# A routed feed-forward in two rounds, its square roots on ScalarE, its fillers issued by SyncE

## The edit

The sorted rows now lie in one buffer. A first table, made in iterations 58 to 61 from the counts of batches 0 to 5, lists 17 tiles that are already full; their slots run two an iteration in the drain, between the pieces of the last two batches' routing. A second table gives the remaining 22 of the 39 slots. Filler rows are written by SyncE with plain DMAs at the loaded end positions. The deviation is a square root on ScalarE and a reciprocal on VectorE; ScalarE takes three of the four relu blocks and VectorE one; VectorE's statistics of a slot stand one step later in program order. The scatter of a batch inside the attention loop moves one iteration later.

```diff
-ROUNDS = ((0, B),)
-R_SLOTS = [(b1 - b0) * KT + E - 1 for b0, b1 in ROUNDS]
-R_CAP = [(b1 - b0) * N + P for b0, b1 in ROUNDS]
-R_FIRST = [sum(R_SLOTS[:r]) for r in range(len(ROUNDS))]
-SLOTS = sum(R_SLOTS)
+ROUNDS = ((6, 17), (B, TILES + E - 1))
+SLOTS = TILES + E - 1
+R_FIRST = [0] + [upto for b1, upto in ROUNDS[:-1]]
+R_COUNT = [upto - first for first, (b1, upto) in zip(R_FIRST, ROUNDS)]
+CAP = B * N + P
+DUMMY = E * CAP
...
+PER = 2
...
     if len(ROUNDS) == 1 or n < PAIRS:
         return range(0)
     top = R_FIRST[-1] - 2
-    return range(-2, 0) if n == PAIRS else range(min(3 * (n - PAIRS - 1), top), min(3 * (n - PAIRS), top))
+    return range(min(PER * (n - PAIRS) - 2, top), min(PER * (n - PAIRS + 1) - 2, top))
...
-    for r, (b0, b1) in enumerate(ROUNDS):
+    for r, (b1, upto) in enumerate(ROUNDS):
         if b1 < B and kt == 3 and b1 * NP + 10 <= n < b1 * NP + 14:
             return r, n - b1 * NP - 10
         if b1 == B and n in (PAIRS + 9, PAIRS + 10) and kt % 2 == 0:
             return r, 2 * (n - PAIRS - 9) + kt // 2
...
-    rows = [nc.dram_tensor(f"rows{r}", (E * cap + P, ROW), F32, kind="Internal").ap() for r, cap in enumerate(R_CAP)]
+    rows = nc.dram_tensor("rows", (DUMMY + P, ROW), F32, kind="Internal").ap()
...
             sp.wait_ge(r_p, 2)
-            for r in range(len(ROUNDS)):
-                sp.dma_start(rows[r][E * R_CAP[r]:E * R_CAP[r] + P, :], fill[:, :]).then_inc(s_dummy, 16)
+            sp.dma_start(rows[DUMMY:DUMMY + P, :], fill[:, :]).then_inc(s_dummy, 16)
 
             def loads_at(n):
 
                 if len(ROUNDS) == 1 or n < PAIRS - 1:
                     return range(0)
                 top = R_FIRST[-1]
-                return range(0, 2) if n == PAIRS - 1 else range(min(2 + 3 * (n - PAIRS), top), min(5 + 3 * (n - PAIRS), top))
+                first = 2 + PER * (n - PAIRS)
+                return range(0, 2) if n == PAIRS - 1 else range(min(first, top), min(first + PER, top))
 
             def load_slot(t):
                 r = round_of_slot(t)
                 if t == R_FIRST[r]:
-                    b0, b1 = ROUNDS[r]
+                    b1, upto = ROUNDS[r]
+                    if b1 == B:
+                        sp.wait_ge(s_filled, 1)
+                        for e in range(E):
+                            end = sp.value_load(filled[0:1, e:e + 1], min_val=0, max_val=DUMMY - P)
+                            sp.dma_start(rows[bass.ds(end, P), :], fill[:, :]).then_inc(s_fill, 16)
+                        sp.wait_ge(s_fill, 16 * E)
                     sp.wait_ge(s_route, r + 1)
-                    sp.wait_ge(q_scat[r], 16 * KT * (b1 - b0))
-                    sp.wait_ge(s_fill[r], 16 * E)
-                    sp.wait_ge(s_dummy, 16 * len(ROUNDS))
+                    sp.wait_ge(q_scat, 16 * KT * b1)
+                    sp.wait_ge(s_dummy, 16)
                     sp.wait_ge(av_done, PAIRS - 1)
                     sp.wait_ge(pool_sum, 2 * (PAIRS - 1))
-                at_row = sp.value_load(tdest[0:1, t:t + 1], min_val=0, max_val=E * R_CAP[r])
+                at_row = sp.value_load(tdest[0:1, t:t + 1], min_val=0, max_val=DUMMY)
                 sent(sp, t - NR)
-                sp.dma_start(rows_in[:, t % NR, :], rows[r][bass.ds(at_row, P), :]).then_inc(f_rows[t % NR], 16)
+                sp.dma_start(rows_in[:, t % NR, :], rows[bass.ds(at_row, P), :]).then_inc(f_rows[t % NR], 16)
                 e = sp.value_load(texp[0:1, t:t + 1], min_val=0, max_val=E - 1)
...
-                    g.indirect_dma_start(out=rows[round_of(b)], out_offset=bass.IndirectOffsetOnAxis(ap=pos[:, t:t + 1], axis=0),
-                                         in_=pay[:, t, :], in_offset=None).then_inc(q_scat[round_of(b)], 16)
+                    g.indirect_dma_start(out=rows, out_offset=bass.IndirectOffsetOnAxis(ap=pos[:, t:t + 1], axis=0),
+                                         in_=pay[:, t, :], in_offset=None).then_inc(q_scat, 16)
 
             def step(t):
-                w, before = t % NB, (t - 1) % NB
-                if 0 <= t < SLOTS:
-                    pool.wait_ge(f_stat, t + 1)
-                    g.tensor_tensor(frs[:, w, 0:1], fst[:, w, 7:8], eps[:, :], ALU.add).then_inc(f_g, 1)
-                    pool.wait_ge(f_g, t + 1)
-                    g.tensor_tensor(frs[:, w, 0:1], frs[:, w, 0:1], minus_half[:, 0:1], ALU.pow).then_inc(f_rstd, 1)
+                before = (t - 1) % NB
                 if 0 <= t - 1:
                     pool.wait_ge(f_norm, t)
...
-                if q == 1 and 0 <= b - 2 < B:
+                if q == (2 if n < PAIRS else 1) and 0 <= b - 2 < B:
                     scatter(b - 2)
...
-                if fills_at(n):
-                    r, experts = fills_at(n)
-                    pool.wait_ge(s_fpos, r + 1)
-                    for e in experts:
-                        g.indirect_dma_start(out=rows[r], out_offset=bass.IndirectOffsetOnAxis(ap=fpos[:, r, e:e + 1], axis=0),
-                                             in_=fill[:, :], in_offset=None).then_inc(s_fill[r], 16)
...
+                if 0 <= t - 1:
+                    w = (t - 1) % NB
+                    act.wait_ge(f_stat, t)
+                    a.activation(frs[:, w, 0:1], fst[:, w, 7:8], ACT.Sqrt, bias=eps[:, :]).then_inc(f_sq, 1)
                 if 0 <= t + 1 < SLOTS:
                     u, w = (t + 1) % NB, (t + 1) % NW
                     act.wait_ge(f_h, t + 2)
                     ge(act, f_z, t + 2 - NB)
-                    for c in range(2):
+                    for c in range(3):
                         ins = a.activation(hcol[:, u, c, :], h_ps[(t + 1) % 2][:, 0, c * P:(c + 1) * P], ACT.Relu,
                                            bias=w1st[:, w, F + c:F + c + 1])
                     ins.then_inc(f_r0, 1)
...
-                of = base[:, round_of(b), :]
...
             def table(r, part_):
 
-                b0, b1 = ROUNDS[r]
-                count, dummy, tiles_ = R_SLOTS[r], float(E * R_CAP[r]), KT * (b1 - b0)
+                b1, upto = ROUNDS[r]
+                last, count, tiles_ = b1 == B, R_COUNT[r], KT * b1
                 a0, a1, numbers = sa0[:, 0:count, :], sa1[:, 0:count, :], iotas[:, 0:count]
                 columns = slice(R_FIRST[r], R_FIRST[r] + count)
                 if part_ == 0:
                     dve.wait_ge(q_route, b1)
                     dve.wait_ge(av_done, 7 * NP)
-                    v.tensor_scalar(fpos[:, r, :], base[:, r, :], part[:, 0:1], None, ALU.add).then_inc(s_fpos, 1)
-                    link(v.tensor_tensor(ex[:, 0, :], base[:, r, :], first_row[:, r, :], ALU.subtract))
+                    if last:
+                        v.tensor_copy(filled[:, :], base[:, :]).then_inc(s_filled, 1)
+                    link(v.scalar_tensor_tensor(out=ex[:, 0, :], in0=base[:, :], scalar=0.0 if last else 1.0 - P,
+                                                in1=first_row[:, :], op0=ALU.add, op1=ALU.subtract))
                     link(v.tensor_tensor(cmp[:, :, 0:tiles_], over(ex[:, 0, :], tiles_), under(iota128[:, 0:tiles_], E), ALU.is_gt))
-                    link(v.tensor_reduce(ex[:, 1, :], cmp[:, :, 0:tiles_], AX.X, ALU.add))
+                    link(v.tensor_reduce(ex[:, 5, :], cmp[:, :, 0:tiles_], AX.X, ALU.add))
+                    link(v.tensor_tensor(ex[:, 1, :], ex[:, 5, :], taken[:, :], ALU.subtract))
                 if part_ == 1:
                     link(v.tensor_tensor(em[:, :, :], under(ex[:, 1, :], E), tri[:, :, :], ALU.mult))
                     link(v.tensor_reduce(ex[:, 2, :], em[:, :, :], AX.X, ALU.add))
                     link(v.tensor_tensor(ex[:, 3, :], ex[:, 2, :], ex[:, 1, :], ALU.subtract))
-                    link(v.scalar_tensor_tensor(out=ex[:, 4, :], in0=ex[:, 3, :], scalar=-float(P), in1=first_row[:, r, :],
+                    link(v.tensor_tensor(ex[:, 6, :], taken[:, :], ex[:, 3, :], ALU.subtract))
+                    link(v.scalar_tensor_tensor(out=ex[:, 4, :], in0=ex[:, 6, :], scalar=float(P), in1=first_row[:, :],
                                                 op0=ALU.mult, op1=ALU.add))
+                    if not last:
+                        link(v.scalar_tensor_tensor(out=ex[:, 7, :], in0=ex[:, 2, :], scalar=float(count), in1=taken[:, :],
+                                                    op0=ALU.min, op1=ALU.add))
+                        link(v.tensor_scalar(ex[:, 6, :], ex[:, 3, :], float(count), None, ALU.min))
+                        link(v.tensor_tensor(taken[:, :], ex[:, 7, :], ex[:, 6, :], ALU.subtract))
                 if part_ == 2:
                     link(v.tensor_tensor(a0, under(ex[:, 2, :], count), over(numbers, E), ALU.is_gt))
                     link(v.tensor_tensor(a1, under(ex[:, 3, :], count), over(numbers, E), ALU.is_le))
@@ -968,36 +965,37 @@
                     link(v.tensor_reduce(sl[:, 0, 0:count], a1, AX.X, ALU.add))
                     v.tensor_copy(texp[:, columns], sl[:, 0, 0:count])
                 if part_ == 3:
```

(86 more changed lines are left out.)

## What the kernel has to compute

```python
# x: (8 batches, 512 tokens, 128); LN = layer norm
xn  = LN(x) * gamma + beta                    # after a plain LN
att = softmax(rope(q) @ rope(k).T * 0.125) @ v @ w_out     # 16 heads of 64
x1  = x + LN(att)
xs  = LN(x1)                                  # all 4096 tokens
aff = xs @ centroids.T                        # 8 experts
e, alpha = argmax(aff), sigmoid(max(aff))
h   = relu((LN(xs) * ln_g[e] + ln_b[e]) @ w1[e].T + b1[e])   # 512 wide
ye  = xs + h @ w2[e].T + b2[e]
out = x1 + LN(alpha * ye + (1 - alpha) * xs)
```

## Where the time went without the edit

| | us |
|---|---|
| median of 3 runs (lowest to highest) | 1182.14 (1181.52 to 1182.37) |
| profiled execution, its own time | 1180.07 |
| span of its trace | 1178.2 |
| busy PE / DVE / ACT / POOL | 1044.4 / 709.4 / 585.8 / 744.3 |
| mean granted TensorE clock | 0.968 of full speed |

### Its profile

The page is one execution under the profiler, slowest core; times in us unless marked ns, Lnnn a source line. Parts: engine busy times, 40 slices in busy tenths (PEclk is TensorE's granted clock), DMA queues, the critical chain, the costliest instruction groups (busy, mean ns, idle before and its releaser), DMA issues.

```text
span 1178.2 us, 18922 instructions
## 1 busy us (share of the span) xinstructions
PE 1044.4 (89%) x6037; PEld 571.5 (49%) x6037; DVE 709.4 (60%) x1272; ACT 585.8 (50%) x877; POOL 744.3 (63%) x599
## 2 busy tenths in 40 slices
PE   2699999999999999999999999999999995157773
PEld 1355545555554555454545454545554431156763
DVE  2467666766766676667667766766676622335553
ACT  3256555665466546654665466456644551123331
POOL 5246656685668566856686668575757664436775
PEclk9999999999999999999999999999999996579997
DMA  4112223222322232223222322232224223166651
GB/s 132 36 46 56 56 64 83 56 56 56 101 56 63 49 107 58 56 57 100 56 56 65 91 56 56 56 91 57 56 55 110 56 58 98 60 174 171 164 163 42
DMA packets 79183, 90.68 MB, mean 77 GB/s; under 512 B 36442, under 2 KB 53854, under 8 KB 79088
## 3 DMA queue, kind: packets, MB, share of 16 engines
q1 hardware_dynamic: 75280, 79.42, 27.0%
q0 software_dynamic: 3808, 10.05, 2.2%
HBM read 44.83 MB, written 11.49 MB: 48 GB/s over the span
## 4 chain that ended last, share of the span: by engine, by line
PE 68%; POOL 14%; issue 6%; ACT 5%; DVE 3%; DMA 2%; SPq 1%; POOLq 0%; DVEq 0%
PE bank L1138 18%; PE st_ps L1121 8%; PE bank L1162 5%; PE bank L1153 5%; PE mx_ps L1098 5%; PE st_ps L1123 4%; PE st_ps L1125 4%; PE st_ps L1127 4%; POOL out L630 3%; POOL rows L614 2%; PE bank L1064 2%; PE bank L1066 2%; PE bank L1065 2%; PE bank L1090 2%; POOL frs L623 2%
## 5 line engine op out<-in xcount | busy, mean ns | idle before, releaser
L900 DVE TENSOR_REDUCE mxp<-mx_ps 128x2 f32<-128x1024 f32 x256 | 313.2, 1224 | 272.7 <-PE mx_ps L1098 272.0
L574 POOL TENSOR_TENSOR psums<-probs 128x1024 f32<-128x1024 f32 x128 | 307.2, 2400 | 199.6 <-PE bank L1153 168.3
L736 ACT ACTIVATE probs<-st_ps 128x1024 f32<-128x1024 f32 x256 | 261.9, 1023 | 280.7 <-PE st_ps L1127 280.6
L1138 PE MATMUL bank<-probs,vals 128*64 128x512 f32 x1024 | 247.9, 605 | 0.0
L569 POOL TENSOR_TENSOR qk<-rope_c,rope_w 128x1024 f32<-128x1024 f32 x64 | 152.5, 2382 | 26.8 <-DMA rope_w<-rope_s 26.6
L1121 PE MATMUL st_ps<-qk_hi,qk_lo 64*128 64x512 f32 x512 | 128.3, 497 | 9.0 <-ACT probs L736 8.9
L581 POOL TENSOR_TENSOR onorm<-osb,rden 128x512 f32<-128x512 f32 x64 | 84.5, 1320 | 66.0 <-PE bank L1162 59.4
L1121 PEld LDWEIGHTS st_ps<-qk_hi,qk_lo 64*128 64x128 f32 x512 | 47.8, 183 | 150.3 <-issue 135.3
L1138 PEld LDWEIGHTS bank<-probs,vals 128*64 128x64 f32 x1024 | 62.1, 136 | 111.0 <-issue 106.2
L887 DVE TENSOR_TENSOR rope_s<-bank,cs 128x512 f32<-128x512 f32 x128 | 87.9, 686 | 42.5 <-PE bank L1066 42.5
L1098 PE MATMUL mx_ps<-qk_hi 64*128 64x512 f32 x512 | 104.8, 405 | 8.9 <-DVE mxp L900 5.4
(11 more groups left out here) (153 smaller groups left out, 1465.6 us busy)
## 6 DMA issues: line engine op xcount, KB each, us to landing
rope_w<-rope_s SPq DMA_DIRECT2D x256, 128.0 KB, 2.4
rden<-rden_row SPq DMA_DIRECT2D x128, 128.0 KB, 2.9
vals<-in_w1x SPq DMA_DIRECT2D x39, 259.0 KB, 2.9
rows_in<-rows SPq DMA_DIRECT2D x39, 194.0 KB, 2.7
xraw<-in_x SPq DMA_DIRECT2D x8, 256.0 KB, 2.9
xq<-in_x SPq DMA_DIRECT2D x8, 256.0 KB, 4.3
w2s<-in_w2t SPq DMA_DIRECT2D x8, 256.0 KB, 3.2
probs<-in_wqk SPq DMA_DIRECT2D x4, 256.0 KB, 6.6
```

The source lines that it names most:

```text
L574: g.tensor_tensor(psums[:, half, :, :], probs[:, n % 2, 2 * half, :, :], probs[:, n % 2, 2 * half + 1, :, :], ALU.add).then_inc(pool_sum, 1)
L736: a.activation(probs[:, n % 2, kt, :, :], st_ps[:, :, :], ACT.Exp, scale=SCALE).then_inc(exp_done, 1)
L900: v.tensor_reduce(mxp[:, j % 2, qt, 0:P:DH], mx_ps[:, :, :], AX.X, ALU.max).then_inc(max_read, 1)
L1138: ins = t_.matmul(o_ps[halves(h), :], vals[:, b % 2, kt, c0:c0 + DH], probs[:, n % 2, kt, h, :], start=(kt == 0), stop=(kt == KT - 1))
```

## Forecast, written ahead of the run

GpSimd was taken to bound the tail's slots; from a span of 1178.2 us, gains of 65 (slots), 6 (fillers) and 2 (filled pipeline) less 20 (drain) and 2 (ScalarE changes) left 1127, forecast as 1128 us, between 1110 and 1148.

## Timing with the edit

Change in run time: -4.0%.

The changed kernel takes 1135.0 us (median of 4 runs, 1132.13 to 1135.63) beside 1181.83 us for the kernel before on the same chip: a ratio of 0.9599, 95% interval 0.9582 to 0.9617. The profiled execution took 1132.13 us, its span is 1130.4 us, 47.8 us shorter than before. It was the fastest of the four.

A forecast was written before the change was run, and what follows sets the result against it.

The forecast's parts named there:

- The slots: Tail: 39 slots at 3.15 us, 123 us, become 24 at 2.4, 58 us, a gain of 65 us.
- the pipeline, already filled: Late slots in the tail: a pipeline that is already filled gains about 2 us.
- The forecast of 2.4: Late slots: TensorE, busy 15.32 of 20 us, sets a new period of about 2.4 us, GpSimd close below it.
- The drain: Last denominators to the last batch's first scatter, 39 us before: estimated to grow by 20 us.
- The mechanism: Drain: every engine runs in program order, so each hand-over of the routing waits behind two slots.
- The fillers: Last batch's first scatter to first slot's load: fillers leave GpSimd's queue, 18 us become about 12, a gain of 6.
- Changing between exponentials and roots on ScalarE: ScalarE in the tail: changing between exponentials and square roots takes about 2 us back.
- The feared slower way: Slot loop: root's wait or table reload makes slots 4.7 us; late slots 113 us, drain 40 more, about 1200 us.
- The first table runs on a VectorE with slack and should cost nothing that counts.: First table, on VectorE: the engine has slack, so the table should cost nothing that counts.
- the sum: Whole span, from 1178.2 us: slots gain 65, fillers 6, filled pipeline 2; drain loses 20, ScalarE's changes 2; leaves 1127.

## Looking back

### Why the time fell as forecast, and which terms were off

The forecast was 1128 us, between 1110 and 1148; measured were 1135.0. The direction, the engine and the place were right. The main cause is that the slots of the feed-forward are paced by GpSimd, and that its addition of eps and its power (0.20 and 0.57 us a slot) went to other engines: result scatters start 2.28 us apart instead of 3.15. With this light slot and SyncE's fillers, but all 39 slots after the last routing, the kernel took 1143.95 us, 37 of the 47 us; with the root back on GpSimd (and VectorE's statistics in their old place) and two rounds kept, scatters were 3.15 us apart again and the kernel took 1161.99 us, 27 more than the changed one. The two rounds are the smaller part, 9 us on top of the light slot.

Term by term:

- The slots: 39 at 3.15 us were to become 24 at 2.4, a gain of 65 us, and the pipeline, already filled, was to gain 2 more. Measured 71.5, from the first late load to the last scatter. The surplus is in the filling: from the first late load to the first scatter of results behind it, 15.17 us became 6.84, a gain of 8.3. From scatter to scatter the gain was 63.2 (118.80 to 55.64 us). The count of slots was one off, as 25 results left after the last routing, and the period was 2.32 us on the mean and 2.28 for long stretches. The forecast of 2.4 came from TensorE's busy time, 15.32 of 20 us. That was no floor: in the changed kernel TensorE's second-layer matmuls of successive slots start 2.12 us apart when nothing holds them. The better figure stood in GpSimd's rows of the kernel before: its last slot, without a power behind it, followed its neighbour by 2.32 us.
- The drain was to grow by 20 us; it grew by 27.35, and with all 39 slots after the last routing it was 39.88 us again. The mechanism was the one named: every engine runs in program order, so the hand-overs of the routing wait behind slots. What was too small is the price. Up to the last output projection on TensorE the drain lost 11.4 us. The write of the last pair's reciprocals was issued 3.15 us after VectorE had them (990.63 to 993.78), behind the loads of slots 2 and 3 on SyncE, where the gap had been 0.03 us (984.73 to 984.76); the product with them started on GpSimd at 1002.20, right behind a slot's scatter. From that projection to the last batch's first scatter it lost 15.9 us, the most at two hand-overs: TensorE's matmuls of the last routing started 3.85 us after VectorE's result instead of 0.15, and the scatter 4.35 us after its positions instead of 0.28, each time behind a slot. No run moved one of these alone; they are read from the trace, and they do not add up to the whole.
- The fillers: 18 us were to become about 12, and 9.46 were measured. From SyncE's first filler to the first load of a late slot it took 11.3 us (1049.55 to 1060.82), and 10.9 with all slots after the last routing. The stretch is shorter because the scatter at its start came late: the first filler was issued 1.81 us ahead of it, and 0.93 behind it with all slots after the last routing. So some 2 us of what the drain lost come back here.
- Changing between exponentials and roots on ScalarE was put at 2 us. The trace has three table loads in the tail, at 997.68, 1043.67 and 1045.54, each 1.28 us, 3.84 in all; what of it was exposed is inside the drain's 27 us. The feared slower way, a reload or a wait in every slot's loop that makes a slot take 4.7 us, did not come: the root itself takes 0.29 us and only two slots of the drain load the table for it. (Its sum gives 1222 us if its 40 us come on top of the drain's 20, and not the 1200 that were stated.)
- "The first table runs on a VectorE with slack and should cost nothing that counts." This is the step that failed. Busy share was read as free time. Four operations of 128x136 elements, 0.27 to 0.29 us when alone, took 1.54, 2.36, 1.28 and 2.32 us in a row beside GpSimd's large operations; TensorE waited 4.62 us for the maxima behind them, and its matmuls after that ran at about half speed (0.77 against 0.42 us for the same two). The iteration took 19.94 us instead of 12.81. With these operations spread one to a quarter of an iteration it took 13.77, and the kernel 1126.86 us, 8 us less than the changed one. That is 17 us below the kernel with all slots after the last routing: without this stall the rounds are worth about what the sum gave them, 18, though both of its sides were larger (42.1 us less in the late slots, 25.4 more in the drain).

So the measured median lies 7 us above the forecast, and the stall of 8 us that the sum put at nothing is the term that it lacked. The other terms came out near in sum partly by luck: in the profiled execution, with a span of 1130.4 us where the sum gives 1127.2, the attention loop ended 5.6 us late and the drain, table loads included, took 5.4 more than forecast, while the slots gave 4.5, the fillers 2.6 and the end 0.7 back.

### What to carry to other kernels

A stage that one engine paces is priced by that engine's own chain, the waits between its instructions included: take the instructions away and look for a row where they are already missing. Overlapping two stages on in-order queues buys the work that is hidden less every hand-over that now waits behind it; here 43.7 us less in the late slots (106.19 to 62.48) cost 26.5 us in the drain (39.88 to 66.35) and the stall of 8 us in the attention loop, and 9 us were left. Small operations added to a loop are placed by what they wait for and what waits behind them, not by the engine's busy share.

### What the runs showed of the hardware

VectorE's operations on two SBUF tensors did not run beside GpSimd's large ones: those at 933.03, 934.61, 937.00 and 938.32 in the changed kernel, all of one size, ended 0.15 to 0.16 us after GpSimd's operation, however long that took, while a reduction of one SBUF tensor of the same size took 0.30 us at 940.67 in the middle of GpSimd's multiplication. The Trainium skill (SBUF — State Buffer, section "SBUF: two separate sides") says the same: an operation of VectorE with two SBUF inputs and one of GpSimd that reads SBUF take a shared pair of ports as an exclusive lock for the whole instruction; the trace agrees for GpSimd's operations of 128x512 and 128x1024 elements, with 2.36 us against 0.29. For a small one it does not: in the kernel that spreads the first table's operations over the quarters of an iteration, a power of 128x4 on GpSimd lasted 1.04 us from 933.16, as its span has it, and an operation of VectorE on two SBUF tensors began at 933.83 inside it and took its usual 0.29 us. One SBUF input does not always keep an operation free: the conversion of 128x17 elements to integers right behind that reduction took 0.79 us beside the same multiplication, where it took 0.26 with the operations spread.

TensorE's granted clock fell from 2.4 to 1.2 GHz when the engine took up work again after its 4.62 us of standing still. In the changed kernel it was 1.00 of full speed up to 943 us, 0.50 from 944 to 946, and 1.00 again from 947:

```profile
942.00:943.00 1.00, 0.00 (x0) 0.00 (x0) 0.92 (x1) 0.00 (x0) 0.00 (x0) 1.00 0.00 0
944.00:945.00 1.00, 1.00 (x4) 0.29 (x4) 1.00 (x1) 0.00 (x0) 0.00 (x0) 0.50 0.00 0
947.00:948.00 1.00, 1.00 (x12) 0.16 (x10) 0.68 (x6) 0.60 (x1) 0.00 (x0) 1.00 0.00 0
```

The columns are those of the busy times above. The eight matmuls at 943.77 took 3.29 us; the same eight took 1.94 at 951.65. Here the wait was paid a second time, in the clock.

A switch of ScalarE's table cost 1.28 us and no more: its last activation ended at 997.67, the load ran from 997.68, the root started at 998.98. The Trainium skill (ScalarE: Activation LUTs, section "What ACT_TABLE_LOAD costs") gives about 1283 ns, which the trace shows, and a drain of about 1380 ns on top, which it does not.
